# Attention denominators summed once per block, row maxima asked for later, holographic memories with merged operations and clamps on GpSimd, scan operands in PSUM

### What does this kernel compute?

```python
scores = jnp.einsum('bqhk,bphk->bhqp', q, k) / sqrt(64)
pattern = softmax(jnp.where(causal, scores, 0.0), axis=-1)
z = jnp.einsum('bhqp,bphk->bqhk', pattern, v)
```

```python
def step(v, binder, probe):                      # all (1, T, 16, 64), complex
    mem = jnp.cumsum(v * binder, axis=1)
    return jnp.real(mem * probe) / sqrt(arange(1, t + 1))
k = exp(1j * 10 * (x @ Wk)); rotors = exp(1j * t * freqs)
out = gate0 * step(v, rotors, conj(rotors)) + gate1 * step(v, conj(roll(k, 1)), k)
return out.reshape(B, T, 1024) @ Wo
```

### Which lines change?

Attention: the exponentials of all key tiles of a block are added up by GpSimd in a buffer of their own (two of them, in turn), and TensorE sums this over the keys once per block; six buffers of exponentials instead of eight, each freed by itself; the transposition of a pair's maxima stands at step 37 of the pair before instead of step 35. Memories: positions, constants and loads of weights are issued inside the normalization; the two angles, the four products and the four finals lie in common tensors and are handled by fewer, wider instructions; the gate is multiplied into the output weights once; the clamps are GpSimd's; the result is added to X from PSUM. Mixer: two intermediate results are written back to PSUM instead of to SBUF. Mixer's output: another order of the same instructions.

```diff
--- attention
-    GROUP = 4
-    PROBS = 2 * GROUP
+    PROBS = 6
...
+            if p and u[0] == "row":
+                s = p * NI - 3
...
-                def den(g):
-                    p, (b, k) = g * GROUP // NI, items[g * GROUP % NI]
-                    o = blocks.index((p, b))
-                    pe.wait_ge(S["summed"], (GROUP - 1) * (g + 1))
-                    if k == 0 and o:
+                def den(o):
+                    p, b = blocks[o]
+                    pe.wait_ge(S["summed"], adds_to[p * NI + last_of[b]])
+                    if o:
                         pe.wait_ge(S["den_read"], o)
                     for h in range(2):
                         r = slice(h * DH, (h + 1) * DH)
-                        last = nc.tensor.matmul(psN[r, :], K.ones[:, r], prob[:, g * GROUP % PROBS, h * BANK:(h + 1) * BANK],
-                                                start=(k == 0), stop=(k == TPB * b), skip_group_check=True)
+                        last = nc.tensor.matmul(psN[r, :], K.ones[:, r], psum_of[:, o % 2, h * BANK:(h + 1) * BANK], start=True, stop=True)
...
-                    if s >= 6 and (s - 6) % GROUP == 0 and (s - 6) // GROUP < NS // GROUP:
-                        den((s - 6) // GROUP)
+                    if s >= 3 and s - 3 < NS and items[(s - 3) % NI][1] == TPB * (items[(s - 3) % NI][0] + 1) - 1:
+                        den(blocks.index(((s - 3) // NI, items[(s - 3) % NI][0])))
...
-                    if n >= PROBS and n % GROUP == 0:
-                        act.wait_ge(S["den_done"], n // GROUP - 1)
-                        act.wait_ge(S["pv_done"], n - GROUP)
+                    if n >= PROBS:
+                        act.wait_ge(S["pv_done"], n - PROBS + 1)
+                        act.wait_ge(S["summed"], read_by[n - PROBS])
...
+                    total = psum_of[:, o % 2, :].rearrange(two, h=2)
+                    before = total
+                    if k == 1:
+                        if o >= 2:
+                            pool.wait_ge(S["den_done"], o - 1)
+                        if w == BANK:
+                            before = prob[:, (n - 1) % PROBS, :].rearrange(two, h=2)
+                        else:
+                            nc.gpsimd.tensor_copy(psum_of[:, o % 2, :], prob[:, (n - 1) % PROBS, :]).then_inc(S["copied"], 1)
+                            pool.wait_ge(S["copied"], p + 1)
                     else:
-                        pool.wait_ge(S["summed"], n - 1 - g)
-                    to = prob[:, g * GROUP % PROBS, :].rearrange(two, h=2)[:, :, BANK - w:BANK]
-                    nc.gpsimd.tensor_tensor(to, to, prob[:, n % PROBS, :].rearrange(two, h=2)[:, :, 0:w], ALU.add).then_inc(S["summed"], 1)
+                        pool.wait_ge(S["summed"], adds_to[n] - 1)
+                    nc.gpsimd.tensor_tensor(total[:, :, BANK - w:BANK], before[:, :, BANK - w:BANK], prob[:, n % PROBS, :].rearrange(two, h=2)[:, :, 0:w],
+                                            ALU.add).then_inc(S["summed"], 1)
--- memories
+        layernorm(nc, K, X, xn, xT, on_sync=load, on_pool=number)
+        l2_memories(nc, X, K, xT, pos, consts, gate, freq, rs, wo, wk, wv, cs, loaded, w_loaded)
...
+                nc.scalar.activation(turns[:, :, blocks[b]], ang[:, :, blocks[b]], ACT.Identity, scale=float(1 / (2 * np.pi)),
+                                     bias=consts[:, 0:1]).then_inc(S["rounded"], 1)
...
+                act.wait_ge(S["red3"], n + 1)
+                nc.scalar.activation(turns[:, :, blocks[b]], ang[:, :, blocks[b]], ACT.Abs).then_inc(S["abs_done"], 1)
+                nc.scalar.activation(cs[:, 1:4:2, shifted(b)], ang[:, :, blocks[b]], ACT.Sin).then_inc(S["trig_done"], 1)
...
+            def clamp(n):
+                a = ang[:, :, blocks[n % NB]]
+                pool.wait_ge(S["red2"], n + 1)
+                nc.gpsimd.tensor_scalar(a[:, 0, :], a[:, 0, :], PI, -PI, ALU.min, ALU.max)
+                nc.gpsimd.tensor_scalar(a[:, 1, :], a[:, 1, :], PI, -PI, ALU.min, ALU.max).then_inc(S["red3"], 1)
+
+            clamp(0)
+            for n in range(N):
+                b = n % NB
+                if n + 1 < N:
+                    clamp(n + 1)
+                pool.wait_ge(S["v_copied"], n + 1)
+                if n >= NB:
+                    pool.wait_ge(S["y_ready"], n - NB + 1)
+                pool.wait_ge(S["trig_done"], 2 * (n + 1))
+                if n == 1:
+                    pool.wait_ge(loaded, 48)
+                    for i in range(2):
+                        nc.gpsimd.tensor_tensor(wog[:, i, :, :], wo[:, :, :], bcast(gate[:, i, :].unsqueeze(2), [P, C, D]), ALU.mult).then_inc(S["gated"], 1)
+                two_v = bcast(v[:, blocks[b]].unsqueeze(1), [P, 2, BANK])
+                nc.gpsimd.tensor_tensor(prod[:, 0:2, blocks[b]], two_v, cs[:, 0:2, shifted(b)], ALU.mult).then_inc(S["prods"], 1)
+                nc.gpsimd.tensor_tensor(prod[:, 2:4, blocks[b]], two_v, cs[:, 2:4, blocks[b]], ALU.mult).then_inc(S["prods"], 1)
...
+                for j in range(TPB):
+                    t = b * TPB + j
+                    nc.vector.scalar_tensor_tensor(out=X[:, t, :], in0=psY[:, b, j * D:(j + 1) * D], scalar=rs[:, t:t + 1], in1=X[:, t, :], op0=ALU.mult, op1=ALU.add)
...
+                a, r = ang[:, :, blocks[b]], turns[:, :, blocks[b]]
+                nc.vector.scalar_tensor_tensor(out=a, in0=r, scalar=-TWO_PI_HI, in1=a, op0=ALU.mult, op1=ALU.add).then_inc(S["red1"], 1)
+                dve.wait_ge(S["red1"], n + 1)
+                nc.vector.scalar_tensor_tensor(out=a, in0=r, scalar=-TWO_PI_LO, in1=a, op0=ALU.mult, op1=ALU.add).then_inc(S["red2"], 1)
...
+                dve.wait_ge(S["mems"], 4 * (n + 1))
+                nc.vector.tensor_tensor(prod[:, :, blocks[b]], mem[:, :, blocks[b]], cs[:, :, shifted(b)], ALU.mult).then_inc(S["finals"], 1)
--- mixer, scan
-                    pe.wait_ge(S["gm_ready"], q - 1)
+                    pe.wait_ge(S["mt_ready"], q - 1)
...
-                nc.vector.tensor_tensor(off[:, :], psY[:, q % 2, 0:DI], R[:, q % 2, :], ALU.mult).then_inc(S["off_scaled"], 1)
+                nc.vector.tensor_tensor(psY[:, q % 2, 0:DI], psY[:, q % 2, 0:DI], R[:, q % 2, :], ALU.mult).then_inc(S["off_scaled"], 1)
...
-                    nc.vector.scalar_tensor_tensor(out=mix[:, c, :], in0=xc[c][:, chunk(q)], scalar=skip[:, c:c + 1], in1=off[:, c * P:(c + 1) * P],
+                    nc.vector.scalar_tensor_tensor(out=mix[:, c, :], in0=xc[c][:, chunk(q)], scalar=skip[:, c:c + 1], in1=psY[:, q % 2, c * P:(c + 1) * P],
...
-                nc.vector.tensor_tensor(Gm[:, q % 2, :], psG[:, q % 2, 0:P], K.causal_k[:, :], ALU.mult).then_inc(S["gm_ready"], 1)
+                nc.vector.tensor_tensor(psG[:, q % 2, 0:P], psG[:, q % 2, 0:P], K.causal_k[:, :], ALU.mult).then_inc(S["gm_ready"], 1)
--- mixer, output
+                norms(b)
...
+            for b in range(NB - 1):
+                scaled(b)
+                inverted(b)
+            scaled(NB - 1)
```

More of the change, by code:

```diff
@@ L127, in _ @@
         def _(pool):
+            if on_pool is not None:
+                on_pool(pool)
             pool.wait_ge(rstd_ready, 1)
@@ L205, in diagonal @@
         return k >= TPB * b
+    adds_to = list(itertools.accumulate(int(items[n % NI][1] > 0) for n in range(NS)))
+    read_by = [adds_to[n + (items[n % NI][1] == 0)] for n in range(NS)]
     masks_to = list(itertools.accumulate(int(diagonal(n)) for n in range(NS)))
@@ L547, in add_up @@
                 def add_up(n):
-                    g, r, w = n // GROUP, n % GROUP, width(n)
+                    p, (b, k) = n // NI, items[n % NI]
+                    o, w = blocks.index((p, b)), width(n)
                     pool.wait_ge(S["exp_done"], n + 1)
@@ L588, in _ @@
                     b, k = items[s % NI]
-                    if s % GROUP:
+                    if k:
                         add_up(s)
@@ L688, in divide @@
                     if c == 0:
[L689 removed]
+                        dve.wait_ge(S["den_done"], o + 1)
                         if o:
@@ L1908, in l2_attention @@
 def l2_attention(nc, X, K, W):
+    C = 8
+    ROUND = 12582912.0
     with sublayer(nc) as sp:
@@ L1915, in l2_attention, with load, number, l2_memories @@
         xT = sp.sb("xT", [P, T])
-        layernorm(nc, K, X, xn, xT)
-        l2_memories(nc, X, K, W, xT, xn)
+        pos = sp.sb("positions", [P, T])
+        posi = sp.sb("positions_int", [P, NB, BANK], I32)
+        consts = sp.sb("round_and_half_pi", [P, 3])
+        gate = sp.sb("gate", [P, 2, C])
+        freq = sp.sb("freqs", [P, C])
+        rs = sp.sb("rsqrt_t", [P, NT])
+        wo = sp.sb("wo", [P, C, D])
+        wk = sp.sb("wk_chunks", [P, C * P])
+        wv = sp.sb("wv_chunks", [P, C * P])
+        cs = sp.sb("cos_sin", [P, 4, 1 + T])
+        loaded = sp.sem("loaded")
+        w_loaded = sp.sem("w_loaded")
+        numbered = sp.sem("numbered")
+        def load(sync):
+            sync.dma_start(freq[:, :], W["L2_attn_freqs"]).then_inc(w_loaded, 16)
```

(135 more changed lines are left out.)

162 lines of the change are left out of this document (4 added, 158 removed).

### What does the profiler show before the change?

How to read it: one execution, slowest core, us unless ns; L and a number is a source line. 1 busy time by engine, 2 the same in 40 slices (tenths; PEclk the granted TensorE clock), 3 DMA queues, 4 the chain that set the end, 5 groups by cost and what they waited for, 6 DMA issues and landing times. The chain is left out here.

```text
span 3821.2 us, 52698 instructions
## 1 busy us (share of the span) xinstructions
PE 3211.0 (84%) x19831; PEld 1754.9 (46%) x19863; DVE 2394.6 (63%) x4031; ACT 1759.5 (46%) x3025; POOL 1701.4 (45%) x1274
## 2 busy tenths in 40 slices
PE   5999999999996798949988997666479778798898
PEld 3333333333333398822214332455347457445566
DVE  6776667667635698863124444999777576687212
ACT  2233233233335476648883223877267366323332
POOL 3456555555672587742213443444363253255000
PEclk9999999999998899969998998788789989898899
DMA  1000000000000000000001000000000100000100
GB/s 43 1 1 1 1 1 1 1 1 1 1 1 25 1 2 1 1 5 2 1 1 53 1 1 17 1 1 1 35 1 2 41 1 8 30 6 1 46 1 11
DMA packets 23514, 33.30 MB, mean 9 GB/s; under 512 B 9530, under 2 KB 19492, under 8 KB 22308
## 3 DMA queue, kind: packets, MB, share of 16 engines
q1 hardware_dynamic: 23268, 30.02, 2.4%
HBM read 28.24 MB, written 1.05 MB: 8 GB/s over the span
## 5 line engine op out<-in xcount | busy, mean ns | idle before, releaser
L492 ACT ACTIVATE prob<-ring 128x1024 f32<-128x1024 f32 (+1 forms) x320 | 286.9, 896 | 670.2 <-PE ring L389 670.2
L557 POOL TENSOR_TENSOR prob<-prob 128x1024 f32<-128x1024 f32 (+3 forms) x240 | 467.1, 1946 | 261.5 <-PE outs L405 153.8
L649 DVE TENSOR_REDUCE bank_max<-ring 128x2 f32<-128x1024 f32 (+1 forms) x320 | 337.9, 1062 | 120.6 <-PE ring L450 114.6
L386 PE MATMUL ring<-q,k 64*128 64x512 f32 (+3 forms) x1280 | 314.6, 569 | 5.6 <-DVE bank_max L649 3.3
L405 PE MATMUL outs<-prob,v 128*64 128x512 f32 (+3 forms) x1280 | 305.5, 556 | 3.4 <-POOL prob L586 2.8
L1424 ACT ACTIVATE prob<-scores 128x1024 f32<-128x1024 f32 (+3 forms) x320 | 266.1, 894 | 42.6 <-PE scores L1365 42.4
L1122 PE MATMUL weights<-diag_rz,picked 128*128 128x128 f32 x2048 | 241.9, 279 | 39.7 <-ACT diag_rz L1032 23.5
L1004 POOL TENSOR_TENSOR all_sums<-sim_tile 128x1024 f32<-128x1024 f32 x128 | 247.9, 1967 | 60.2 <-DVE picked L1088 36.0
L2012 PE MATMUL y<-wo,prod 128*128 128x128 f32 x1024 | 170.4, 344 | 109.6 <-DVE prod L2112 109.6
L1122 PEld LDWEIGHTS weights<-diag_rz,picked 128*128 128x128 f32 x2048 | 235.8, 194 | 44.7 <-ACT diag_rz L1032 23.9
L2012 PEld LDWEIGHTS y<-wo,prod 128*128 128x128 f32 x1024 | 164.3, 256 | 134.3 <-DVE prod L2112 134.3
(11 more groups left out here) (513 smaller groups left out, 7265.6 us busy)
## 6 DMA issues: line engine op xcount, KB each, us to landing
rope_tables<-const_xpos SPq DMA_DIRECT2D x2, 2048.0 KB, 7.3
w_all<-in_L_ffn_W SPq DMA_DIRECT2D x2, 2048.0 KB, 11.4
taps_of_channel<-in_l_taps SPq DMA_DIRECT2D x1, 2048.0 KB, 7.3
w_all<-in_L_ffn_Wd SPq DMA_DIRECT2D x1, 1728.0 KB, 14.8
w_all<-in_L_ffn_Wg SPq DMA_DIRECT2D x1, 1584.0 KB, 7.2
w_all<-in_L_ffn_Wu SPq DMA_DIRECT2D x1, 1584.0 KB, 11.1
wqkv<-in_L_ffn_wqkv SPq DMA_DIRECT2D x2, 768.0 KB, 9.5
X<-in_L_attn_resid_pre SPq DMA_DIRECT2D x1, 1024.0 KB, 4.7
```

What stands on the lines that cost most here:

```text
L386: nc.tensor.matmul(ps[:, h * BANK:h * BANK + w], k32[r, p % 2, k * P:(k + 1) * P], q32[r, p % 2, cols], start=True, stop=False)
L492: nc.scalar.activation(prob[:, n % PROBS, :].rearrange(two, h=2)[:, :, 0:w], ring(("qk", n)).rearrange(two, h=2)[:, :, 0:w], ACT.Exp).then ...
L557: nc.gpsimd.tensor_tensor(to, to, prob[:, n % PROBS, :].rearrange(two, h=2)[:, :, 0:w], ALU.add).then_inc(S["summed"], 1)
L649: nc.vector.tensor_reduce(bmax[:, :, t, j], both[:, :, 0:w], axis=AX_X, op=ALU.max).then_inc(S["dve_used"], 1)
```

### What were the times without the change?

| | |
|---|---|
| time, median of 3 (lowest, highest) | 3826.22 us (3824.67, 3832.25) |
| the profiled execution's own time | 3822.87 us |
| its span in the trace | 3821.2 us |
| TensorE busy over the span | 3211.0 us (84%), mean granted clock 0.928 of full speed |
| VectorE, ScalarE, GpSimd busy | 2394.6, 1759.5, 1701.4 us (63, 46, 45%) |
| first attention, 400 to 900 us | TensorE busy 485.4 of 500 us, clock 0.99; GpSimd 283.7 |
| first attention, 900 to 1100 us | TensorE busy 195.8 of 200 us; GpSimd 126.2 |
| memories, 2400 to 2600 us | VectorE busy 200.0 of 200 us; TensorE 134.3, clock 0.82; ScalarE 149.9; GpSimd 87.4 |
| memories, last copy of the normed x to first product | 2363.7 to 2373.0 us |
| VectorE, two operands, 1,024 and 2,048 columns | 1210 ns (mixing); 2732 ns (rope_tables), 2365 ns (acc_BC) |

### What did the forecast say?

TensorE was taken to bound the attention, VectorE the memories and, with TensorE almost as full, the mixer's scan. Attention -53, memories -45, set-up and last pass -12, scan -10 took 3826 to 3706 us, range 3670 to 3755.

### Did it help?

Faster: a run takes 1.3% less time than it did.

The changed kernel takes 3778.07 us (3773.87 to 3780.82) against 3827.44 us (3824.67 to 3832.25) for the kernel before; the ratio is 0.9869, with a 95% interval of 0.9852 to 0.9886. The direction was forecast, the size was not: 49 us came where 120 were expected, and the time lies outside the range.

What follows compares the result with a forecast made beforehand.

Steps and rivals of the forecast that it cites:

- The step that TensorE is the limit in the attention: Attention: TensorE, busy 97 to 98%, is the limit; 48 fewer sums over keys at 1.03 us each remove 49 us.
- The step that asking for the maxima two steps later recovers 14 of 17.6 us of waits: Attention: TensorE idles 17.6 us in seven waits for split maxima; asking two steps later recovers 14, if transfers land in time.
- The term of 10 us for waits that six buffers instead of eight bring back: Attention: GpSimd stays below TensorE despite 48 more additions, but six buffers instead of eight bring back some waits, say 10 us.
- The step that a round of the memories shrinks by 1.6 us, from 11.4: Memories, VectorE: moved clamps 0.84, merged reductions 0.3 and merged finals 0.5 save 1.6 us a round, 52 us.
- The term of 7 us for GpSimd and VectorE getting in each other's way: Memories: some of the 52 us is lost if GpSimd and VectorE get in each other's way, leaving -45 us.
- The term of 12 us for the set-up and the last pass of the memories: Memories: set-up between normalization and first product (9 us) and the separate last pass mostly fall away, -12 us.
- The term of 10 us for the mixer's scan: Mixer's scan: two additions at 345 instead of 937 ns save VectorE 19 us; TensorE is almost as full, so -10.
- The forecast of the other side: Attention and memories: GpSimd becomes the engine waited for, through additions and clamps, giving all back, 3840 us; chance of slower 0.03.

### Why the prediction had the direction and missed the size

**Main cause.** The gain was 49 us where 120 were forecast. By stages of the traces, 36 us were missing in the attention, 31 in the memories and 10 in the mixer. In the attention, 26 of the 36 us came with another order of two things on VectorE. At the end of each pair of heads VectorE made seven small operations on the row maxima ahead of the last reciprocal and the product zT (the attended values divided by their denominators, which TensorE needs for the output). The change let TensorE pass the maxima by, and TensorE then stood 3.2 us per pair for zT and had the lower clock afterwards. With zT made ahead of the maxima and nothing else altered, the kernel took 3750.9 us instead of 3778.1, and the attention ended 26.3 us earlier. The clock between 340 and 380 us was 1.00 instead of 0.91, a mean of the two levels of 1.2 and 2.4 GHz. In the memories, VectorE's operations had been priced by their lengths, which overlap, and GpSimd's products ran into VectorE's final product (the running sums times sines and cosines); in the mixer, a new order of the output stage cost what the scan gained.

**The step that TensorE is the limit in the attention, so that 48 removed sums over keys give 49 us.** Right on the average and wrong at the end of each pair, where VectorE set the pace. From the scores of one step to those of the next, a step that lost its sum went from 3.68 to 2.82 us, so a sum was worth 0.86 and not 1.03 us; 48 of them are 41 us, not 49. A pair that began at the lower clock in both kernels (from 493.3 us before, from 481.8 us after) took 134.9 us before and 132.2 after: six removed sums gave 5.2 us, and its last five steps took 2.4 us of that back. With zT first a pair took 127.5 us. An engine busy 97% of a stage can still meet, once in each period, a point that another engine sets.

**The step that asking for the maxima two steps later recovers 14 of 17.6 us of waits.** This is the step that failed in the attention: it looked at the wait that would go and not at the next thing on the same engine. Waits for maxima and zT together went from 25.1 + 6.7 = 31.8 us to 7.6 + 25.1 = 32.7: nothing gained. Part of the wait was no question of order: zT itself took 1.55 instead of 0.69 us beside a product of GpSimd, and took 0.69 us again when it was made first. With the transposition put back at its old step the kernel took 3788.5 us, so moving it was still worth 10; without the move, TensorE reached the maxima earlier and waited 31.0 us for them. With zT first the two came to 12.1 + 5.8 = 17.9 us, 14 less than before the change, as forecast.

**The term of 10 us for waits that six buffers instead of eight bring back.** The size was right by luck. The waits of TensorE for ScalarE's exponentials stayed at 3.6 us, so the buffers cost nothing that shows there; waits for GpSimd's masks went from 2.8 to 13.4 us, with GpSimd busy 674 instead of 547 us between 140 and 1100 us. No run takes the two apart. Together, 41 + 14 - 11 = 44 us for the attention with zT first, and 43.8 were measured there; the forecast was 53. For the change as it was, 41 - 1 - 11 and some 9 us more at the lower clock give 20 us, an estimate, against 17.5 measured.

**The step that a round of the memories shrinks by 1.6 us, from 11.4.** It shrank by 0.5, from 10.43 to 9.92 us, and the loop by 15 us instead of 45. The first thing that failed was to add up durations. Consecutive instructions on VectorE overlap: a reduction of 512 columns lasts 0.69 us but the next begins 0.60 us after it, a clamp lasts 0.42 and costs 0.34. The durations of a round add up to 11.3 us where it took 10.43, and the gain of the merged reductions was priced by an overhead that was hidden already. VectorE in a round of the changed kernel:

```profile
2501.94 4.80 DVE L2111 TENSOR_TENSOR_SCAN mems<-ones,mems,prods 128x512 f32<-128x512 f32 x4
2506.78 2.78 DVE L2117 TENSOR_TENSOR prods<-mems,cos_sin 128x2048 f32<-128x2048 f32 x1
2509.48 1.21 DVE L2101 SCALAR_TENSOR_TENSOR angles<-turns,angles 128x1024 f32<-128x1024 f32 x1
2510.72 1.23 DVE L2103 SCALAR_TENSOR_TENSOR angles<-turns,angles 128x1024 f32<-128x1024 f32 x1
2511.87 1.28 DVE L2111 TENSOR_TENSOR_SCAN mems<-ones,mems,prods 128x512 f32<-128x512 f32 x1
```

By starts, before and after: running sums 4.72 and 4.84 us, finals 2.63 and 2.70, reductions 2.41 and 2.39, clamps 0.67 and none. Only the clamps came off. The merged final alone is worth 0.42 us, 2.63 to 2.21, as the run with the clamps back on VectorE shows; beside GpSimd it gave nothing. The Trainium skill says in "Perfetto Trace Analysis", section "Optimizing Scalar/DVE Operations", that a profiled length holds about twice the overhead, since half of it overlaps with the next instruction; the trace shows such an overlap, 0.09 us on a reduction of 0.69. It also says that grouping can improve throughput if the engine is saturated, as VectorE is here; the two merged reductions, each waiting for the one before it, gained 0.02 us a round.

**The term of 7 us for GpSimd and VectorE getting in each other's way.** Named, and priced too low. The clamps on GpSimd push its products 1.16 us back, into VectorE's final, which took 2.78 us. With the clamps back on VectorE the final took 2.29 us, from start to start 2.21 instead of 2.70, which is 16 us in 32 rounds, and the kernel 3783.0 us, so a move that took 0.67 us x 32 = 21 us off the limiting engine was worth 5 us (8 in the stage). The Trainium skill, "SBUF — State Buffer", section "Who interferes with whom", says that a VectorE instruction with two SBUF inputs and a GpSimd one that reads SBUF contend, and that one blocks. The traces agree: with GpSimd's products made ahead of its clamps, and so shifted onto VectorE's final and reduction these took 3.20 and 3.20 instead of 2.29 and 1.23 us, while the running sums, with one input in SBUF and one in PSUM, kept 1.26 us throughout. That run took 3851.1 us, so GpSimd's order in the changed kernel was the better of the two.

**The term of 12 us for the set-up and the last pass of the memories.** Right: from the start of the normalization to the first reduction it went from 26.3 to 18.1 us, and behind the last final from 12.4 to 9.0, 11.6 us in all; no run takes this out alone.

**The term of 10 us for the mixer's scan.** The two additions went from 937 to 344 ns as priced. Part came back at once: the next operation with two SBUF inputs, 513 ns before, took 1264, as in the trace it now stands beside GpSimd's long product. The scan gained 6.0 us (200.0 to 194.0), and some 8 in the six other runs, where it took 191.6 to 192.6 us. The new order of the output stage was in the diff and got no term, which put it at nothing; this stage went from 39.0 to 44.6 us. With the old order put back the output stage took 36.9 us, the mixer 228.6, 10.4 less than before the change, and the kernel 3768.9. So the scan's 10 us were somewhat too high, and the order of the output, which had no term, took back what came.

The forecast of the other side, GpSimd becoming the engine waited for in both stages and the time 3840 us, did not come true, but its mechanism was there in part: the masks cost 10.6 us, and GpSimd's products held up VectorE's final.

### What carries over to other kernels?

When an operation is moved later in one engine's order to save a wait, look at what that engine needs next from the same supplier, and at the supplier's own order: the wait goes there unless that comes in time, and exchanging two groups of operations on the supplier can be worth more than the move. Price a merging or a removal by the distance from start to start, not by durations. Before work is given to GpSimd, mark which of VectorE's instructions read two operands from SBUF, and keep GpSimd's reads within the others; and give every hunk of a diff a term, also one that "only" reorders.

### What did the runs show of the hardware?

- Before the change TensorE stood 2.25 us once in each of six pairs. After three of these stalls (359.5, 628.2 and 762.0 us) the mean clock over the 40 us around stayed 1.00; after the other three (493.3, 895.8 and 1030.7 us) it was 0.96 or 0.97. After the change it stood 3.22 us in each of six pairs, and the mean fell to 0.91 or 0.96 every time. With these stalls cut to 0.49 us it was 1.00 every time. So the attention gained 26.3 us where the waits for maxima and zT fell by 14.8.
- VectorE and GpSimd held each other up by nearly whole instructions in turn: GpSimd's product of 2.18 us took 4.23 and its clamp of 0.61 us took 1.58 beside VectorE's operations on two SBUF operands.
- With one VectorE operation taken out of such a meeting, by the traces, the next one met GpSimd: 937 to 344 ns on two additions, 513 to 1264 ns on the product behind them.
